# Powers of the second head issued ahead of the trig rows in the load queue

## The edit

For the second head of the pair after (head 2j+3), the loads of the powers move within the queue. The query side was issued as the last entry of tile 7, the key side as the last of tile 8. Now each is issued right behind the feature store of its tile and ahead of the trig rows (`load_uv`) of that tile. The waits inside `load_pows` and all else stay.

```diff
@@ -688,6 +688,8 @@
                                 store_feat(j, TILES - 1)
                             else:
                                 store_feat(j + 1, tile - 1)
+                            if tile >= TILES - 2:
+                                load_pows(2 * j + 3, tile - TILES + 2)
                             load_uv(*((j + 1, tile + 2) if tile + 2 < TILES else (j + 2, tile + 2 - TILES)))
                             if tile == 0:
                                 load_head(2 * j + 1, j, 1)
@@ -706,9 +708,6 @@
                             if tile == 7:
                                 out_group(j, 1)
                                 load_v(2 * j + 2, j + 1, 0)
-                                load_pows(2 * j + 3, 0)
-                            if tile == 8:
-                                load_pows(2 * j + 3, 1)
 
                     load_pows(1, 1)
                     body(0, True)
```

## The computation

```python
diff = q[:, :, :, None, :] - k[:, :, None, :, :]
near0 = jnp.abs(diff) < 1e-08
safe = jnp.where(near0, jnp.float32(1.0), diff)
s = jnp.where(near0, R, jnp.sin(R * safe) / safe)
score = jnp.prod(s, axis=-1)
a4 = score ** 4
attn = a4 / (jnp.sum(a4, axis=-1, keepdims=True) + EPS)
out = jnp.einsum('bhqk,bhkd->bhqd', attn, v)
```

## Where the time went without the edit

| | before |
|---|---|
| median of 3 runs | 7239.95 us (7224.39 to 7252.23) |
| profiled execution | 7247.34 us, its span 7245.5 us |
| PE / DVE / ACT / POOL busy | 76% / 80% / 60% / 64% |
| granted TensorE clock, mean | 0.883 |
| DMA | 1140.45 MB, 157 GB/s, 53.6% of 16 engines |

### Profiler output for the unedited kernel

The page is one execution under the profiler, slowest core; times in us unless marked ns, Lnnn a source line. Parts: engine busy times, 40 slices in busy tenths (PEclk is TensorE's granted clock), DMA queues, the critical chain, the costliest instruction groups (busy, mean ns, idle before and its releaser), DMA issues. The chain is left out here.

```text
span 7245.5 us, 98899 instructions
## 1 busy us (share of the span) xinstructions
PE 5477.8 (76%) x25869; PEld 2309.8 (32%) x25869; DVE 5787.0 (80%) x6423; ACT 4356.3 (60%) x5646; POOL 4655.7 (64%) x2209
## 2 busy tenths in 40 slices
PE   2110069888888888888888888888888888885787
PEld 1110023333333333333333333333333333332555
DVE  5443069999988989998999889999999999995444
ACT  4332057777666667676776666767766777773121
POOL 2222168878777877787777777877877888772000
PEclk6555589999999999999999999999999999996666
DMA  6889555555555555555555555555555555553100
GB/s 167 208 209 225 179 161 172 165 164 168 162 166 167 166 162 165 166 168 164 165 167 160 163 161 165 165 163 163 170 164 164 169 171 164 165 169 110 28 22 23
DMA packets 303806, 1140.45 MB, mean 157 GB/s; under 512 B 36941, under 2 KB 67892, under 8 KB 288756
## 3 DMA queue, kind: packets, MB, share of 16 engines
q1 hardware_dynamic: 303220, 1133.75, 53.6%
HBM read 797.41 MB, written 343.39 MB: 157 GB/s over the span
## 5 line engine op out<-in xcount | busy, mean ns | idle before, releaser
L766 PE MATMUL f_slots<-f_wq,f_wk 108*128 108x384 f16 x13828 | 3082.8, 333 | 576.2 <-DVE f_prod L1002 229.3
L1002 DVE SCALAR_TENSOR_TENSOR f_prod<-f_slots,f_prod 128x768 f32<-128x768 f32 x2592 | 2457.7, 948 | 277.0 <-PE f_slots L766 274.3
L1002 DVE SCALAR_TENSOR_TENSOR f_expo<-f_slots,f_expo 128x768 f32<-128x768 f32 x2592 | 2462.0, 950 | 199.4 <-PE f_slots L766 129.4
L1042 POOL TENSOR_TENSOR f_prod<-f_prod,f_expo 128x768 f32<-128x768 f32 x864 | 1843.8, 2134 | 567.5 <-DVE f_prod L1002 555.7
L766 PEld LDWEIGHTS f_slots<-f_wq,f_wk 108*128 108x128 f16 x13828 | 1048.2, 98 | 2773.0 <-DVE f_prod L1002 986.9
L1036 POOL TENSOR_TENSOR f_expo<-f_expo,f_last 128x768 f32<-128x768 f32 x865 | 1575.0, 1821 | 286.1 <-ACT f_last L898 275.1
L891 ACT ACTIVATE f_prod<-f_slots 128x768 f32<-128x768 f32 x865 | 699.2, 808 | 886.5 <-PE f_slots L766 886.4
L898 ACT ACTIVATE f_last<-f_slots 128x768 f32<-128x768 f32 x865 | 701.9, 811 | 679.5 <-PE f_slots L766 647.5
L757 PE MATMUL f_slots<-f_ex 98*128 98x384 f16 x5190 | 1003.0, 329 | 63.0 <-ACT f_prod L891 38.1
L1025 POOL TENSOR_TENSOR f_uu<-f_uu,f_vb 128x1152 f32<-128x1152 f32 x297 | 785.2, 2644 | 73.2 <-DMA f_vb<-s_ktrig 52.5
L905 ACT ACTIVATE f_pow<-f_prod,f_r 128x768 f32<-128x768 f32 x864 | 803.3, 930 | 24.9 <-POOL f_prod L1042 24.9
(11 more groups left out here) (131 smaller groups left out, 3050.9 us busy)
## 6 DMA issues: line engine op xcount, KB each, us to landing
f_wq<-s_feat SPq DMA_DIRECT2D x195, 648.0 KB
f_wk<-s_feat SPq DMA_DIRECT2D x195, 648.0 KB
s_feat<-f_part SPq DMA_DIRECT2D x396, 288.0 KB, 11.1
f_uu<-s_qtrig SPq DMA_DIRECT2D x301, 216.0 KB
f_vb<-s_qtrig SPq DMA_DIRECT2D x301, 216.0 KB
f_uu<-s_ktrig SPq DMA_DIRECT2D x297, 216.0 KB
f_vb<-s_ktrig SPq DMA_DIRECT2D x297, 216.0 KB
f_odd<-s_qpows SPq DMA_DIRECT2D x66, 576.0 KB
```

What stands on the lines that cost most here:

```text
L766: mm = nc.tensor.matmul(slots[:, slot, k, 0:QC], wk[:, par, pair, kt], wq[:, par, pair, q], start=True, stop=True)
L1002: nc.vector.scalar_tensor_tensor(limb, slots[:, CHAIN_SLOTS[c % 2], :, 0:QC], GNORM, limb, ALU.mult, ALU.mult).then_inc(chained, 1)
L1042: nc.gpsimd.tensor_tensor(prod[:, w % RING], prod[:, w % RING], expo[:, w % RING], ALU.mult).then_inc(completed, 1)
```

## Timing with the edit

Run time stayed within half a per cent, up by 0.26%.

| | before | after |
|---|---|---|
| median of 19 runs | 7239.95 us | 7260.47 us |
| ratio, 95% interval | 1 | 1.0026 [1.0016, 1.0036] |
| profiled span | 7245.5 us | 7250.3 us |
| DVE busy | 5787.0 us | 5794.3 us |
| DVE idle from 2000 to 6000 us | 345.9 us | 362.0 us |

What follows compares the result with a forecast made beforehand. It took VectorE's multiplies to set the pace, with one hole per pair from late powers: 7240 - 436 for the hole + 90 for new waits = about 6894; predicted 6890 us, range 6780 to 7060.

Steps and rivals of the forecast that it cites:

- VectorE sets the pace between holes: Attention stage: VectorE's six multiplies per step run almost back to back, until one hole in every pair of heads.
- a hole ahead of TensorE passes whole to VectorE: One pair: GpSimd stands 14.25 us for the powers, TensorE's next matmul waits behind it, and VectorE stands 14.39 us.
- the powers were late because of their place: Load queue: trig rows start at 3359.76, powers are issued only at 3390.18, though their projection is due near 3358.35.
- would land in time ahead of the trig rows: Powers put in front issue near 3362, some 28 us earlier, and land before the product wants them at 3394.
- the price of the new order: Next pair's first two tiles: rows queue behind about 1.2 MB of powers, 5 to 10 us later; about 90 us together.
- new waits of 2 to 4 us a pair: Expected in each of 32 pairs from the later trig rows, about 90 us together.
- nearly always issuing: The load queue rarely waits for a semaphore; its longest sum is 132.4 us in 4000.
- The strongest opposite case: Queue ahead of GpSimd is the limit; hole moves to the multiply of rows, about 7300 us; slower had chance 0.03.
- The term for the hole: GpSimd's waits for the second head's query-side powers, 435.9 us over the run; the whole about 436 us can close.
- The hole of 14.25 us: GpSimd's wait for the powers in one pair, its product starting at 3408.33; taken as whole on the path.

## Afterwards

### Why the prediction was wrong

It said 6890 us (6780 to 7060), faster by 350 us; measured was 7260.47 us, 20.5 us slower than before.

The main cause: in the kernel before, the single queue that issues all loads and stores, with the transfers that hold up its issues, sets the time of a pair of heads. It needs some 10 us more for each pair than the arithmetic does, and these 10 us show as one hole, at whichever transfer comes last against its use. The change reorders the queue and takes nothing out of it, so the hole moved from GpSimd's wait for the powers at step 26 (237.4 us in 4000 before, 11.8 us after) to TensorE's wait for the features, mainly the second head's at step 8 (11.8 us before, 199.8 + 41.0 us after). VectorE, which does the multiplies, stood idle 345.9 us of these 4000 before and 362.0 us after. With half of the bytes of the second head's features left out, the kernel before took 6919.87 us with the powers in their old place, and the changed kernel 6922.05 us; with half of the first head's left out, the changed kernel took 6936.01 us. Once the queue has room, the place of the powers is worth nothing. The 327 us between 7246.74 and 6919.87 us are 10.2 us for each of 32 pairs.

Point by point:

- That VectorE sets the pace between holes, and that a hole ahead of TensorE passes whole to VectorE, was right: after the change, too, 10.31 us on TensorE came with 10.15 us on VectorE.
- That the powers were late because of their place, and would land in time ahead of the trig rows, was right. In one pair after, they went out 0.4 us behind the start of the product of step 20, where 31.8 us had lain between the two before, and at step 26 the even product started with no idle time.
- The step that failed was the price of the new order: that the whole hole closes and only new waits of 2 to 4 us a pair, 90 us in all, come back. About 10 us a pair came back, nearly all of the hole. The prediction read that the queue rarely waited for a semaphore, and took from it only that it was "nearly always issuing". That was the sign of the bottleneck: the queue waited 37.0 us for the engines' data in 4000 us, and 1002.0 us once the halved features gave it room. Its issues took 3342.6 us of the 4000 before and 3354.5 us after, the same work in another order, so what the powers gained the entries behind them lost.
- The strongest opposite case was named rightly, that the queue itself is the limit and the hole moves. It should have had a far larger chance than 0.03 for slower and 0.05 for within 0.5%, where the measured time lies. Its size and its place were off: two more microseconds a pair were forecast and 0.6 measured, and it looked at the trig rows (66.6 us in 4000 after) and not at the features, whose waits of 11.8 us in 9 times showed that they already came with little to spare.
- The term for the hole was too large as well. Of the 435.9 us of waits for the powers, 142.9 us in 2 waits lie before 1000 us, at the start of the attention, where the change acts on nothing; 293 us in 30 pairs could close, 9.8 us each. The hole of 14.25 us from which the prediction argued was near the longest, 14.4 us; the mean from 2000 to 6000 us is 10.3 us. These are the waits of the kernel before from 700 to 1000 us:

```profile
POOL f_evn L1030 <- DMA f_evn<-s_qpows: 142.9, 2, 100.1
```

The queue's stops count as well as its issues. With the second head's features taken from older data, so that the queue need not wait until the last tile's stores land (5.8 us a pair, 132.4 us in 23), the kernel before took 7085.71 us in place of 7246.24, and the changed kernel 7089.36 in place of about 7260, with not a byte less to move: about 5.0 and 5.3 us a pair. The page DMA: Bandwidth & Descriptors of the Trainium skill says, in its section on the anatomy of one DMA (told there of GpSimd's path), that any semaphore wait happens on the issuing sequencer before dispatch; the traces agree for SyncE's queue, where this wait is the 132.4 us just named, and taking it away gave back nearly all of it. In the other direction, 12 transfers of 4 bytes in each pair took 6.9 us of the queue and cost the kernel before 102 us, 3.2 us a pair. So queue time is not always paid in full.

What makes the changed kernel slower by 20.5 us is not settled. The queue now stops for the projection ahead of the moved load, 11.2 us in 4000, where it had not stopped before. At a microsecond for a microsecond, and 32 pairs of 177 us, that would be an estimated 16 us at most. It was not tried alone.

### What to carry to other kernels

Before a load is moved up in a queue, ask how much of the time the queue waits for the engines. If that is next to nothing, as here (37.0 us in 4000), the queue may well be the limit. The wait seen at a consumer then marks only the entry with the least slack, and a new order moves that wait; what helps is to take bytes, stops or issues out of the queue. The test is cheap: halve a transfer that has nothing to do with the wait, and see whether the wait goes.

### What was not expected of the hardware

The queue was the limit while its DMA engines were busy 55% on average from 2000 to 6000 us. After a feature load of six transfers of 648 KB each, one later issue of trig rows stood 13.64 us, where the median of all issues is 0.77 us, and with the load halved the issue in that place took 0.95 us. Leaving out half of such a load (about 1.9 MB of some 29 MB a pair) changed the queue's waits for data from 37.0 to 1002.0 us in 4000 us, some 40 us more a pair, far more than 6.5% of its time. What shrank was the hold-ups: issues of more than 1.5 us made 1721.5 us of these 4000 before and 637.0 us with half of the load left out. So the hold-ups grew with the bytes that the queue had sent, and mean busy share does not show it. Whether it is the DMA engines that hold an issue up, and which of them, these runs do not separate.

The same page of the Trainium skill, in its section on why a DMA increments its semaphore by 16, says that a transfer uses k of the 16 engines, the largest k up to 16 that divides the slowest dimension of both sides, and that for a queue such as SyncE's these are the lowest-numbered. By that rule it is an estimate that the loads of trig rows, whose slowest dimension on the DRAM side has 2, 4 or 6 entries, run on at most 6 engines and those of features, with 36 rows, on 12, so that the lowest-numbered carry the most. No run here shows the engines one by one, so this stays open.
